# Attention part: the input loaded between the first weight pieces, one wait for each matrix, and the late pieces spread over two bodies

**Profiler page.** One profiled execution on the slowest core, in us unless ns is written; L12 is line 12 of the kernel. 1 busy time (PEld: TensorE's weight loads), 2 busy tenths in 40 slices (PEclk: granted clock), 3 DMA queues, 4 the chain that ended last, 5 costly groups with the idle time before them and its releaser, 6 DMA issues. The chain is left out here.

```text
span 2355.6 us, 60628 instructions
## 1 busy us (share of the span) xinstructions
PE 2255.4 (96%) x20928; PEld 2119.0 (90%) x20928; DVE 1553.3 (66%) x3458; ACT 1138.9 (48%) x2748; POOL 637.5 (27%) x868
## 2 busy tenths in 40 slices
PE   5999999999999999999999996699999999999995
PEld 4999999999999999999999996689888988888894
DVE  5656656656656656666666654477777777777774
ACT  4555555555555555555555553234333433333342
POOL 0212212212212212212212211144434444443443
PEclk8999999999999999999999998799999999999997
DMA  5011111111111111111111102222322322232221
GB/s 182 26 33 31 35 32 31 35 32 31 35 32 31 35 32 31 35 32 31 35 32 31 35 26 74 70 69 83 90 76 75 94 77 75 79 93 76 75 85 55
DMA packets 118085, 127.84 MB, mean 54 GB/s; under 512 B 36128, under 2 KB 114336, under 8 KB 117792
## 3 DMA queue, kind: packets, MB, share of 16 engines
q1 hardware_dynamic: 118048, 127.36, 18.6%
HBM read 70.43 MB, written 25.17 MB: 41 GB/s over the span
## 5 line engine op out<-in xcount | busy, mean ns | idle before, releaser
L1120 PE MATMUL g_banks<-g_w_hi,g_hT_hi 128*128 128x384 f32 x1152 | 405.7, 352 | 11.9 <-issue 11.9
L743 DVE SCALAR_TENSOR_TENSOR gate<-tanh,half 128x256 f32<-128x256 f32 x384 | 163.2, 425 | 368.4 <-ACT tanh L578 365.3
L1120 PE MATMUL g_banks<-g_w_lo,g_hT_hi 128*128 128x384 f32 x1152 | 391.5, 340 | 0.0
L1120 PE MATMUL g_banks<-g_w_hi,g_hT_lo 128*128 128x384 f32 x1152 | 391.1, 340 | 0.0
L335 PE MATMUL hidden<-x1T_hi,w_hi 128*128 128x256 f32 x1152 | 345.1, 300 | 2.1 <-DVE x1T_lo L735 2.1
L576 ACT ACTIVATE half<-hidden,col 128x256 f32<-128x256 f32 x384 | 182.1, 474 | 316.7 <-PE hidden L335 316.6
L335 PE MATMUL hidden<-x1T_hi,w_lo 128*128 128x256 f32 x1152 | 323.7, 281 | 0.0
L335 PE MATMUL hidden<-x1T_lo,w_hi 128*128 128x256 f32 x1152 | 322.5, 280 | 0.0
L841 POOL TENSOR_SCALAR power<-power 128x2 f32<-128x2 f32 x64 | 14.1, 220 | 1067.2 <-ACT squares L564 1067.2
L468 PE MATMUL y<-w_hi,h_lo 128*128 128x384 f32 x768 | 259.2, 338 | 0.0
L468 PE MATMUL y<-w_hi,h_hi 128*128 128x384 f32 x768 | 258.9, 337 | 0.0
(11 more groups left out here) (143 smaller groups left out, 5224.8 us busy)
## 6 DMA issues: line engine op xcount, KB each, us to landing
g_acc<-g_itself SPq DMA_DIRECT2D x256, 96.0 KB, 2.1
xT_in<-in_xT SPq DMA_DIRECT2D x32, 384.0 KB, 3.1
x_in<-in_x SPq DMA_DIRECT2D x32, 384.0 KB, 3.0
mid<-normed SPq DMA_DIRECT2D x32, 384.0 KB, 2.5
g_m_in<-mid SPq DMA_DIRECT2D x32, 384.0 KB, 3.3
g_m_res<-mid SPq DMA_DIRECT2D x32, 384.0 KB, 3.8
out<-g_result SPq DMA_DIRECT2D x32, 384.0 KB, 2.5
scratch<-scratch SPq DMA_DIRECT2D x128, 50.0 KB, 1.9
```

The lines of the kernel that those rows point to most:

```text
L743: dve.scalar_tensor_tensor(out=gate[:, c % 2, :], in0=tanh[:, c % 2, :], scalar=1.0, in1=half[:, c % 2, :], op0=ALU.add, op1=ALU.mult).the ...
L1120: mm = pe.matmul(banks[:, 3 + n % 3, 0:D], x[:, k, t * P:(t + 1) * P], w[:, r + k, :], start=(q == 0), stop=(q == len(terms) - 1))
```

**Old kernel.**

| | before |
|---|---|
| time, median of 3 | 2355.22 us |
| profiled execution, its time and its span | 2357.37 us, 2355.6 us |
| busy: PE, PEld, DVE, ACT, POOL | 2255.4 (96%), 2119.0, 1553.3 (66%), 1138.9 (48%), 637.5 us (27%) |
| one weight piece: ACT to `w_hi`, DVE to `w_lo` | 0.84 us, 0.95 us |
| granted TensorE clock, mean of the span | 0.98 |

**Reference program.**

```python
# part 0, "attention"
q, k, v = split_heads(x @ wq + bq), split_heads(x @ wk + bk), split_heads(x @ wv + bv)   # 8 heads of 48
attn = softmax(q @ k^T * dh**-0.5 + adj)
x1 = rmsnorm(x + (attn @ v) @ wo + bo, alpha1, gamma1)
x2 = rmsnorm(x1 + silu(x1 @ w1 + b1) @ w2 + b2, alpha2, gamma2)      # w1: 384 x 1536, w2: 1536 x 384
mid = layernorm(x + x2)
# part 1, "graph": two layers of softmax(h h^T / sqrt(384)) * adj, normalised, with three 384 x 384
# matrices, a layernorm and a relu in each; then out = layernorm(mid + result)
```

**Patch.** The first xT is loaded, rounded and subtracted between weight pieces 1 and 2, and the load of the rows of biases stands right behind piece 5. TensorE waits for two pieces ahead of the queries of step 0, three ahead of the keys, five ahead of the values and all six ahead of the first output projection; it waits for piece 11 ahead of the first hidden chunk, and then for one more piece ahead of every second chunk of the down projection. Pieces 6 to 17 get landing buffers in which the feed-forward's own buffers take part (`ffn`), and a semaphore each. In body 0 ScalarE rounds pieces 6 to 8 ahead of the next xT, and pieces 9 to 13 in between and behind the softmax and head operations; VectorE subtracts pieces 6 to 11 in body 0. The other pieces are rounded and subtracted in body 1: ahead of the x1 transposes and within the feed-forward's loop over c. GpSimd's `add_gamma` and `start_res2` of step 0 use landing buffers, and now wait until piece 15 and piece 17 are subtracted; the second load of x stands behind the swap of values. In the graph part only semaphores are merged.

```diff
-        late_stage = [b[:, :, :].rearrange("p t d -> p (t d)") for b in (res2, x_gamma, normed, squares)]
-        late = len(late_stage)
+        big = [b[:, :, :] for b in (squares, res2, x_gamma, normed)]
+        landing = dict(zip(range(PIECES_FIRST, PIECES_ALL),
+                           (big[0], ffn0, ffn1, *big[1:], ffn0, ffn1, *big[1:], big[1])))
 
         def piece(n):
 
-            landed = scratch[:, n * 2 * D:(n + 1) * 2 * D] if n < PIECES_FIRST else late_stage[(n - PIECES_FIRST) % late]
-            return landed.rearrange("p (r d) -> p r d", d=D)
...
-            for n in range(PIECES_FIRST):
-                sp.dma_start(piece(n), weights[:, n * 2 * D:(n + 1) * 2 * D]).then_inc(first_in[n], 16)
-            sp.wait_ge(consts, 3)
+            def load_pieces(first, end):
+                for n in range(first, end):
+                    if n >= PIECES_UP:
+                        sp.wait_ge(w_left, {12: 8, 13: 9, 14: 10, 15: 11, 16: 12, 17: 15}[n])
+                    sp.dma_start(piece(n), weights[:, n * 2 * D:(n + 1) * 2 * D].rearrange("p (r d) -> p r d", d=D))\
+                        .then_inc(piece_in[n], 16)
+
+            load_pieces(0, 2)
             load_xT(0)
-
-            def load_late(m):
-                n = PIECES_FIRST + m
-                if m >= late:
-                    sp.wait_ge(w_left, n - late + 1)
-                sp.dma_start(piece(n), weights[:, n * 2 * D:(n + 1) * 2 * D]).then_inc(late_in[m % late], 16)
+            load_pieces(2, PIECES_FIRST)
+            sp.dma_start(row[:, :, :], rows).then_inc(row_in, 16)
...
                 if n is not None:
                     load_xT(n)
+                if f is not None and e is None:
+                    load_pieces(PIECES_ALL - 1, PIECES_ALL)
+                if a is not None and (f is None or e is not None):
+                    load_x(a)
                 if f is None and a is not None:
-                    sp.dma_start(row[:, :, :], rows).then_inc(row_in, 16)
-                    for m in range(late):
-                        load_late(m)
-                if a is not None:
-                    sp.wait_ge(x_gamma_done.sem, x_gamma_done.upto(a - 1))
-                    sp.wait_ge(consts, 3)
-                    sp.dma_start(x_in[:, :, :], x.rearrange("(s t p) d -> s p t d", t=TILES, p=P)[a])\
-                        .then_inc(x_loaded.sem, 16)
+                    load_pieces(PIECES_FIRST, PIECES_UP)
                 if a is not None:
                     for t in range(TILES):
                         swap_values(a, t)
+                if a is not None and f is not None and e is None:
+                    load_x(a)
                 if e is not None:
...
                         sp.dma_start(scratch[:, m * 2 * D:(m + 1) * 2 * D], next_weights[:, m * 2 * D:(m + 1) * 2 * D])\
                             .then_inc(next_in[m], 16)
                 if f is None and a is not None:
-                    for m in range(late, PIECES_LATE):
-                        load_late(m)
+                    load_pieces(PIECES_UP, PIECES_ALL - 1)
 
...
-            pe.wait_ge(w_left, PIECES_FIRST)
             pe.wait_ge(const_in, 32)
 
...
-            def output(f):
+            def output(f, e):
+                if e is None:
+                    pe.wait_ge(w_left, PIECES_FIRST)
...
 
             def queries(a, f):
+                if f is None:
+                    pe.wait_ge(w_left, 2)
...
                 if f is not None:
                     pe.wait_ge(o_added.sem, o_added.upto(f, 1))
+                else:
+                    pe.wait_ge(w_left, 3)
...
 
-            def values(a, t):
+            def values(a, f, t):
+                if f is None:
+                    pe.wait_ge(w_left, 5)
...
-            def hidden_chunk(f, c):
+            def hidden_chunk(f, c, e):
                 if c == 0:
-                    pe.wait_ge(w_left, PIECES_FIRST + PIECES_LATE)
+                    if e is None:
+                        pe.wait_ge(w_left, PIECES_UP)
...
-            def down(f, c, a):
+            def down(f, c, e, a):
+                if e is None and c % 2 == 0:
+                    pe.wait_ge(w_left, PIECES_UP + c // 2 + 1)
                 pe.wait_ge(h_rounded.sem, h_rounded.upto(f, c))
...
+            round_pieces(0, 2)
             round_xT(0)
+            round_pieces(2, PIECES_FIRST)
+            act.wait_ge(const_in, 32)
+            act.wait_ge(consts, 6)
+
+            act.wait_ge(w_left, PIECES_FIRST)
 
             def body(i, a, f, e, n):
                 if f is not None:
                     for m in range(KC):
                         copy_keys(a, m)
                 if f is not None:
+                    if e is None:
+                        round_pieces(14, 15)
                     round_x1T(f)
+                if f is None and a is not None:
+                    round_pieces(PIECES_FIRST, 9)
                 if n is not None:
                     round_xT(n)
+                if f is None and a is not None:
+                    round_pieces(9, 10)
+                    for t in range(TILES):
+                        exps(a, t)
+                        copy_probT(a, t)
+                    round_pieces(10, 11)
+                    round_heads(a, 0)
+                    round_pieces(11, 12)
+                    round_heads(a, 1)
+                    round_pieces(12, 14)
+                if f is not None and e is None:
+                    round_pieces(15, 16)
                 for c in range(FC):
                     if f is not None:
...
                             round_chunk(f, c - 1)
-                    elif a is not None:
-                        round_late(c)
-                    if a is not None:
+                    if a is not None and f is not None:
...
                             round_heads(a, 1)
+                    if e is None and f is not None and c in (6, 7):
+                        round_pieces(c + 10, c + 11)
...
                     dve.sem_inc(passed_dve, 1)
                     dve.bn_aggr(moments[:, t, :], stats[:, t, :]).then_inc(z_moments.sem, 1)
 
+            left_pieces(0, 2)
             left_xT(0)
+            left_pieces(2, PIECES_FIRST)
+            dve.wait_ge(consts, 6)
+            dve.wait_ge(w_left, PIECES_FIRST)
 
...
                 if e is not None:
                     last_sum(e, 0)
                 if f is not None:
+                    if e is None:
+                        left_pieces(12, 13)
                     add_output(f, 1)
+                    if e is None:
+                        left_pieces(13, 14)
                 if e is not None:
                     last_sum(e, 1)
                 if a is not None:
                     finish_x1(f, 1)
                 if e is not None:
                     last_moments(e)
+                if f is not None and e is None:
+                    left_pieces(14, 15)
...
                 if f is not None:
                     left_x1T(f)
                 if a is not None:
+                    if f is None:
+                        left_pieces(PIECES_FIRST, PIECES_FIRST + 1)
                     copy_values(a, 1)
+                    if f is None:
...
+                if f is None and a is not None:
+                    softmax_shift(a, 1)
+                    left_pieces(PIECES_FIRST + 2, 9)
+                    scale_heads(a, 0)
+                    left_pieces(9, 10)
+                    scale_heads(a, 1)
+                    left_heads(a, 0)
+                    left_pieces(10, 11)
+                    left_heads(a, 1)
+                    left_xT(n)
+                    left_pieces(11, 12)
...
                         gate_chunk(f, c)
                         if c:
                             left_chunk(f, c - 1)
-                    elif a is not None:
-                        left_late(c)
-                    if a is not None:
+                    if e is None and f is not None and c in (2, 7, 8):
+                        left_pieces({2: 15, 7: 16, 8: 17}[c], {2: 16, 7: 17, 8: 18}[c])
...
             def body(i, a, f, e, n):
                 if f is not None:
                     rms(f, sq1, power1, scale1, rms1)
+                    if e is None:
+                        pool.wait_ge(w_left, 16)
                     add_gamma(f)
+                    if e is None:
+                        pool.wait_ge(w_left, PIECES_ALL)
```

More of the change, by code:

```diff
@@ L67 @@
 SCRATCH = max(S_END, G_PIECES * 2 * D)
-PIECES_FIRST, PIECES_LATE = W1 // 2, FC
+PIECES_ALL, PIECES_FIRST, PIECES_UP = WROWS // 2, W1 // 2, W2 // 2
 assert PIECES_FIRST * 2 * D <= S_V
@@ L103, in pipeline, with attention_block @@
     body(STEPS + 1, None, None, STEPS - 1, None)
-def attention_block(nc, x, xT, adj, weights, cols, rows, ident, mid, scratch, next_weights, next_in):
+def attention_block(nc, x, xT, adj, weights, cols, rows, ident, mid, scratch, next_weights, next_in, passed_pe, passed_dve, passed_pool):
     ctx = ExitStack()
@@ L164, in attention_block @@
```

(73 more changed lines are left out.)

**Forecast.** TensorE was taken to bound nearly all of the kernel (96% busy), except its first 47 us. 13.1 us won up to the first output projection and 0.7 us lost in body 1: 2355.2 - 13.1 + 0.7 = 2342.8 us, range 2339.0 to 2347.5.

**Outcome.** New time over old: 0.9963, so close to no change.

The changed kernel took 2346.72 us (median of 6 runs, 2344.22 to 2348.67), against 2355.17 us before (6 runs on the same chip). The ratio is 0.9963, with a 95% interval of 0.9952 to 0.9973: faster by 8.5 us, or 0.36% of the median. The profiled execution of the changed kernel has a span of 2346.9 us (2355.6 before).

The account below looks back on a forecast made before the run.

Parts of the forecast that it names:

- the late weight pieces no longer stand in the chain of body 0: Body 0, scores to output projection: only pieces 8 to 10, not twelve late pieces, stand between softmax and head operations.
- The start: Kernel's start: xT as third load puts the first matmul at 9.5 us instead of 14.72, 5.2 us earlier.
- the landing: Kernel's start: xT as third load should land at about 7.3 us; before, its rounding began at 12.57 us.
- The chain of body 0: Scores to output projection: some 12.7 us without DMA waits instead of 20.55; output starts near 34.3 us, 13.1 us earlier.
- the clock would fall: Body 0's sparse stretch: the granted clock, 0.50 in 34 to 51 us before, will still fall there.
- Body 1: Body 1 takes six pieces, 0.84 us on ScalarE and 0.95 us on VectorE each; 0.7 us lost to first-chunk waits.
- recover in the first microseconds of body 1, as before: Start of body 1: the granted clock, fallen in body 0's sparse stretch, comes back as it did before; no size given.
- both have slack beside a busy TensorE: Body 1: ScalarE and VectorE can absorb six pieces, 0.84 and 0.95 us each; only 0.7 us is lost.
- GpSimd's postponed sums: Body 1: GpSimd's postponed res2 and res1 should be done before body 2 needs them.
- The forecast's way to a slower time: Bodies 1 and 2: late res1 idles TensorE over 13 us, half clock, about 2359 us; chance of slower 0.02.
- The rest shifts as a whole: Everything after body 1 is TensorE-bound and keeps the lead: 2355.2 - 13.1 + 0.7 us.
- the projections: First matmul to scores: other pieces land while queries run, waits for each matrix cost little; scores start near 21.6 us.

**Why the prediction was right in direction, and 3.9 us too low.**

The forecast was a first matmul at 9.5 us, the first output projection at 34.3 us, and 0.7 us lost in body 1: 2342.8 us, in a range of 2339.0 to 2347.5, faster with a chance of 0.95. Measured were 2346.72 us against 2355.17 us before: 8.5 us of the 12.4 forecast. In the profiled runs body 2, the first of the loop, begins 8.56 us earlier (84.48 instead of 93.04 us), and the account below is made from these two traces.

**Main cause of the gain: the late weight pieces no longer stand in the chain of body 0.** From the first scores to the first output projection TensorE needed 20.55 us before and 14.74 us after. Before, VectorE subtracted six late pieces (5.7 us) between the softmax and the first heads and was idle for 2.57 us until ScalarE had rounded them; after, it subtracts one there. With new buffers and new start kept, and only the order of the pieces put back, the stretch was 18.95 us, body 2 began 4.97 us earlier than before instead of 8.56, and the kernel took 2349.75 us against 2356.05 (whole times differ by some microseconds that arise behind body 2, so the lead at body 2 is the finer measure). So 4.2 of the 5.8 us are the order, and 1.6 us came with the new start, loads and buffers. With the old start put back instead, the stretch stayed short (15.20 us) and the kernel took 2349.58 us against 2356.05. The forecast named this mechanism, and it held.

**The start: right mechanism, 1.0 us too large.** The forecast had xT ready at 7.3 us and the first matmul at 9.5 us, 5.2 us earlier. (Its 0.84 and 1 us add up to 9.1 us only; 9.5 us fits the 2.15 us that passed before between the start of xT's rounding and the first matmul, and 2.09 us passed after.) xT was ready at 8.41 us and the first matmul came at 10.50 us, 4.22 us earlier. The failed step is the landing, 1.1 us late. The load was issued at 3.68 us among the pieces on both sides of it, and the 16 DMA engines were busy for 0.98, 0.95 and 0.96 of the three stretches of 2 us from 4 to 10 us; that this sharing delayed it is likely, and no run tested it. In five profiled runs with xT as third load it was ready at 8.26 to 8.95 us, and in a sixth, with the new start alone, at 10.73 us. That the lead of the start would be kept was right: with the start alone the chain of body 0 took 20.26 us, against 20.55, and the kernel 2352.29 us against 2356.05.

**The chain of body 0: the term that was mis-sized, 12.7 us forecast and 14.74 measured.** The forecast does not list the lengths it counted, but it said that the clock would fall, and 12.7 us is what the chain takes when it does not fall. So what the half clock costs inside the chain seems to have been left out of the sum. The clock fell at about 28.6 us (reckoned from its mean, 0.58 in 28 to 32 us; it was 0.50 in 32 to 36 us). From then on one group of four transposes took 1.11 us instead of 0.66, two groups of contexts 1.11 instead of 0.68 each, and two groups of three transposes 0.90 instead of 0.55 each, 2.0 us together. When 46 spare matmuls kept TensorE busy in its gaps, the clock stayed at 1.00 and the chain took 12.84 us: the sum was right for a full clock. The Trainium skill, in "TensorE: Matmul & The Clock Gate", Part 1, says that the clock gate has only two levels, full or half. The rows of 1.00 and 0.50 agree, and those between them are windows in which it changed.

**Body 1: 0.7 us forecast, 1.85 measured.** The forecast put its 0.7 us into waits in the first chunks of the feed-forward, and the trace has no wait there. (It also counted six pieces for each engine; ScalarE rounds two of the six in body 0 already.) The loss is three other terms. First, "recover in the first microseconds of body 1, as before" was too kind: the clock came back some 5.2 us after the output projection began instead of some 3.5 us (reckoned from the mean clock of the windows in which it changed, 0.72 in 40 to 44 us, and before 0.64 in 48 to 52 us), so the stretch up to the x1 transposes took 13.60 us instead of 12.80. With the gaps filled it took 11.19 us. Second, "both have slack beside a busy TensorE" failed at one place: the subtraction of piece 17, 0.95 us, stood on VectorE just ahead of the head operations, and TensorE waited 0.61 us for `heads_out`; moved one round later, the stretch fell from 25.90 to 25.10 us, against 25.12 before. Third, 0.27 us behind it, where GpSimd's operations lay beside VectorE's; that they caused these 0.27 us was not tested by itself.

**GpSimd: done in time, but not free.** The forecast looked only at when GpSimd's postponed sums would be ready, and they were (79.2 us, with body 2 from 84.48 us). What it did not look at is what they hold up meanwhile: in the changed kernel VectorE's operation for `h_lo` (the part of the hidden activations left by their rounding) took 2.10 us beside one of them instead of 0.42. With piece 17 one round later the operations for the gate and for `h_lo` took 2.05 us each, TensorE waited 1.93 us, its clock fell, and the kernel took 2349.15 us against 2355.58; with GpSimd's two operations cut to 8 of 384 columns they took 0.43 and 0.46 us, and the kernel 2345.94 us against 2355.22. VectorE's queue was the same in both, so contention with GpSimd is shown to be the cause of that wait. The forecast's way to a slower time was late sums that leave TensorE idle for more than 13 us. No such wait occurred; in the variant with piece 17 later TensorE was delayed by slowed VectorE operations instead, and that stretch grew by 3.7 us.

**The rest shifts as a whole: right.** From body 2 to the end of the attention part the lead is 8.6 to 8.9 us in every body, and it is 8.7 us in the span (2346.9 against 2355.6).

Added up: 1.0 (start) + 2.0 (chain) + 1.15 (body 1) = 4.2 us less gain than forecast, and some 0.4 us more in the projections (11.78 us instead of 12.16, which the forecast had taken as unchanged; that stretch differs by 0.7 us between runs with the same code up to there). That is 3.8 us in all, and the measured median lies 3.9 us above the forecast. That the two agree so closely is partly luck, as executions of one kernel differ by 4 to 5 us.

**What to carry to other kernels.**

In a prologue, put work that is not needed yet behind the chain that is, on every engine's queue: the order alone was worth 4.2 us here, more than the 1.6 us that came with the new start, loads and buffers, though some 1.05 us of it was lost again in the next body. If the profile before shows the clock at half in such a sparse stretch, size what stays there at half; here it stayed down for some 5.2 us of the dense work behind it too. Spare matmuls in the gaps gave back 1.9 us in the stretch and 2.4 us behind it. When a wait moves a GpSimd operation into a dense loop, ask not only whether its result comes in time but which VectorE operations it will lie beside.

**What the runs showed of the hardware.**

VectorE operations on 128x256 elements with two inputs in SBUF took 0.42 us alone, 2.05 to 2.10 us where they began beside a GpSimd operation on 128x768 elements that had some 1.8 us still to run, and 1.09 us where it had 0.8 us to run. They were back at 0.43 and 0.46 us when it was cut to 128x16. An operation beside it that takes one of its two inputs from PSUM (for `heads_out`, at 75.91 us in the changed kernel) kept its 0.56 us. The GpSimd operations took 1.81 to 1.85 us, and 2.50 us where one began while VectorE's subtraction for xT was under way (76.60 to 77.55 us, with piece 17 one round later). The Trainium skill, in "SBUF — State Buffer", section "Who interferes with whom", says that a VectorE instruction with two SBUF inputs contends with a GpSimd instruction that reads SBUF. These runs agree: each slow VectorE operation ends with the GpSimd one, within 0.3 us (79.49 and 79.21 us in the changed kernel).

A single wait of 1.93 us in otherwise dense work brought the clock to 0.55 and 0.60 in the four microseconds behind it, after TensorE had been busy for 0.34 us of 2; together they made that stretch 3.7 us longer than the 7.69 us it otherwise takes.

The landing of one and the same load, issued at 3.68 or 3.69 us in six profiled runs, let ScalarE begin at 8.26 to 8.95 us in five of them and at 10.73 us in the sixth, with the new start alone. Its loads up to 6 us are the same and issued at the same times. Whether its late landing is chance or comes of something else in that kernel is open, as there is one profile of it; it took 2.3 of the 4.2 us that the start brought in the changed kernel.
